# Gate/up blocks that alternate PSUM pairs, ScalarE tables asked for ahead, and a second PSUM home for the second normalisation's tiles

## The diff under test

Three things are changed in the program, and the tables are reordered in a few places around them.

1. `gu_bank` gives the banks of a gate/up block. The first three blocks in program order, (0,0), (1,0) and (0,1), keep their pairs. From the third chunk step on the pair is 1-b instead of b, so that (1,1) goes to the pair of (1,0) and all later blocks follow in turn. TensorE waits for the product before the last one at each block; at (1,1) it waited for the last one.
2. ScalarE gets steps `table`: an activation on a tiny tile, Exp ahead of the second attention, and Silu ahead of each feed-forward stage's first Silu.
3. The second normalisation's tiles 0 to 3 go to banks 5 and 1 in turn instead of bank 5 alone, and a transpose waits for the remainder of the tile before the last one.

Beside that, the gate/up products in the last unit are issued in two halves of six matmuls, `idle` moves to memory that stays its own for the whole program, and some neighbouring steps change places.

```diff
         POOL_FIRST = [
-            ("ln", 0, ("a", 2, 7)), ("q", 0, (0, 1)), ("q", 0, (1, 1)), ("q_out", 0, 0), ("q_out", 0, 1),
-            ("k_rot", 0, 0), ("q", 0, (2, 1)), ("q_out", 0, 2), ("q", 0, (3, 1)),
+            ("ln", 0, ("a", 2, 7)), ("q", 0, (0, 1)), ("q", 0, (1, 1)), ("q_out", 0, 0), ("k_rot", 0, 0),
+            ("q_out", 0, 1), ("q", 0, (2, 1)), ("q_out", 0, 2), ("q", 0, (3, 1)),
         ]
         ACT_FIRST = [
-            ("ln", 0, ("c", 2, 6)), ("ln", 0, ("c", 2, 7)), ("q_out", 0, 0), ("q_out", 0, 1), ("k", 0, 0),
+            ("table", 0, 0), ("ln", 0, ("c", 2, 6)), ("ln", 0, ("c", 2, 7)), ("q_out", 0, 0), ("q_out", 0, 1),
...
@@ PE_LAST: products of gate/up in halves
-            ("gu", 0, (0, 1, 0)), ("ln", 0, ("t", 3, 7)), ("gu", 0, (0, 1, 1)), ("gu", 0, (1, 0, 0)),
-            ("gu", 0, (1, 0, 1)),
+            ("pv", 0, (3, 3)), ("gu", 0, (0, 1, 0, 0)), ("y", 0, 3), ("ln", 0, ("t", 3, 6)),
+            ("gu", 0, (0, 1, 0, 1)), ("ln", 0, ("t", 3, 7)), ("gu", 0, (0, 1, 1, 0)), ("gu", 0, (0, 1, 1, 1)),
...
@@ ACT_LAST
-            ("t", 0, (3, 0)), ("ln", 0, ("c", 3, 4)), ("t", 0, (3, 1)), ("silu", 0, 0), ("t", 0, (3, 2)),
+            ("t", 0, (3, 0)), ("ln", 0, ("c", 3, 4)), ("t", 0, (3, 1)), ("table", 0, 1), ("silu", 0, 0),
@@ def ln_bank
             if n == 1 and t < TB:
-                return bank[5]
+                return bank[1 if t % 2 else 5]
@@ PE_A
-            ("ln", 1, 0), ("t", 1, 2), ("pv", 1, 1), ("t", 1, 3), ("ln", 1, 1), ("ln", 1, 2), ("pv", 1, 2),
+            ("ln", 1, 0), ("t", 1, 2), ("ln", 1, 1), ("pv", 1, 1), ("t", 1, 3), ("ln", 1, 2), ("pv", 1, 2),
@@ ACT_A
-            ("o", 0, 0), ("norm", 1, 1), ("v", 1, 0), ("s", 1, 2), ("s", 1, 3), ("norm", 1, 2), ("norm", 1, 3),
+            ("o", 0, 0), ("norm", 1, 1), ("v", 1, 0), ("s", 1, 2), ("s", 1, 3), ("table", 0, 1), ("norm", 1, 2),
...
+        def gu_bank(i, b, j):
+
+            first = isinstance(i, int) and (i == 0 or (i, b) == (1, 0))
+            return bank[2 * (b if first else 1 - b) + j]
...
+            def table(silu_next):
+
+                act.activation(idle[:], mhalf[:, :, 0], ACT.Silu if silu_next else ACT.Exp)
...
@@ TensorE, transposes of the second normalisation
-                        pe.wait_ge(*((a_min, NT) if t < TB else (a_ptl, NT)))
-                        need(pe, ln_lo, NT + t if t < TB else 0)
+                        if t < TB:
+                            pe.wait_ge(*((a_lo, 4) if t % 2 else (a_min, NT)))
+                        else:
+                            pe.wait_ge(a_ptl, NT)
@@ TensorE, gate/up blocks of a feed-forward stage
-                        if isinstance(i, int) and i == 1:
-                            if b == 0:
-                                continue
-                            pe.wait_ge(f_zd, done)
-                        else:
-                            pe.wait_ge(f_zd, done - 1)
+                        if isinstance(i, int) and i == 1 and b == 0:
+                            continue
+                        pe.wait_ge(f_zd, done - 1)
                         for j in range(2):
-                            gate_up(b, j, i, par, bank[2 * b + j][:], (f_gate, f_up)[j])
+                            gate_up(b, j, i, par, gu_bank(i, b, j)[:], (f_gate, f_up)[j])
```

More of the change, by code:

```diff
@@ L102, in build @@
         mhalf = sb("mhalf", [P, TB, 1])
+        idle = sb("idle", [P, TB])
         small_end = place[0]
@@ L119, in build @@
         ao_lo = sb("ao_lo", [P, NB, SEQ], F32R)
-        idle = sb("idle", [P, TB])
         a_bias = sb("a_bias", [P, 3])
@@ L378, in build @@
         POOL_FIRST = [
-            ("ln", 0, ("a", 2, 7)), ("q", 0, (0, 1)), ("q", 0, (1, 1)), ("q_out", 0, 0), ("q_out", 0, 1),
-            ("k_rot", 0, 0), ("q", 0, (2, 1)), ("q_out", 0, 2), ("q", 0, (3, 1)),
+            ("ln", 0, ("a", 2, 7)), ("q", 0, (0, 1)), ("q", 0, (1, 1)), ("q_out", 0, 0), ("k_rot", 0, 0),
+            ("q_out", 0, 1), ("q", 0, (2, 1)), ("q_out", 0, 2), ("q", 0, (3, 1)),
         ]
         ACT_FIRST = [
-            ("ln", 0, ("c", 2, 6)), ("ln", 0, ("c", 2, 7)), ("q_out", 0, 0), ("q_out", 0, 1), ("k", 0, 0),
-            ("vT", 0, 0), ("v", 0, 0), ("q_out", 0, 2),
+            ("table", 0, 0), ("ln", 0, ("c", 2, 6)), ("ln", 0, ("c", 2, 7)), ("q_out", 0, 0), ("q_out", 0, 1),
+            ("k", 0, 0), ("vT", 0, 0), ("v", 0, 0), ("q_out", 0, 2),
         ]
@@ L421, in build @@
             ("t", 0, (1, 0)), ("s", 0, (2, 1)), ("t", 0, (1, 1)), ("w", 0, 9), ("s", 0, (2, 2)),
-            ("norm", 0, (2, 1)), ("norm", 0, (2, 2)), ("w", 2, 0), ("q_out", 1, 0), ("s", 0, (2, 3)),
+            ("norm", 0, (2, 1)), ("norm", 0, (2, 2)), ("q_out", 1, 0), ("s", 0, (2, 3)), ("w", 2, 0),
             ("pv", 0, (1, 1)), ("norm", 0, (2, 3)), ("s", 0, (3, 0)), ("q_out", 1, 1), ("norm", 0, (3, 0)),
@@ L429, in build @@
         DVE_ZERO = [
-            ("scale", 0, (0, 0)), ("s", 0, (0, 0)), ("scale", 0, (0, 1)), ("q_out", 0, 3), ("s", 0, (0, 1)),
+            ("q_out", 0, 3), ("scale", 0, (0, 0)), ("s", 0, (0, 0)), ("scale", 0, (0, 1)), ("s", 0, (0, 1)),
             ("scale", 0, (0, 2)), ("s", 0, (0, 2)), ("scale", 0, (0, 3)), ("k_rot", 1, 0), ("s", 0, (0, 3)),
@@ L469, in build @@
             ("s", 0, (1, 3)), ("norm", 0, (1, 2)), ("norm", 0, (1, 3)), ("norm", 0, (2, 0)), ("s", 0, (2, 0)),
[2 rows of a table removed]
+            ("ln", 0, ("c", 3, 2)), ("t", 0, (1, 0)), ("t", 0, (1, 1)), ("s", 0, (2, 1)), ("s", 0, (2, 2)),
+            ("norm", 0, (2, 1)), ("norm", 0, (2, 2)), ("norm", 0, (2, 3)), ("pv", 0, (1, 1)), ("s", 0, (2, 3)),
             ("ln", 0, ("c", 3, 3)), ("s", 0, (3, 0)), ("s", 0, (3, 1)), ("norm", 0, (3, 0)), ("gu", 0, 1),
@@ L765, in run_a @@
                     act.wait_ge(f_gate, 1)
-                    silu(0, 0)
+                    silu(0, 0, 0)
+                elif what == "table":
+                    table(t)
                 elif what == "qk":
@@ L794, in run_a, with silu @@
                     act.activation(ao_hi[:, b, :], a_pv_bank(b)[:], ACT.Copy).then_inc(a_oh, 1)
-            def silu(slot, b):
-                act.activation(f_sil[:, slot, :], bank[2 * b][:], ACT.Silu, scale=1.0 / 128.0)\
+            def silu(slot, i, b):
+                act.activation(f_sil[:, slot, :], gu_bank(i, b, 0)[:], ACT.Silu, scale=1.0 / 128.0)\
                    .then_inc(f_silu, 1)
@@ L807, in ffn, with block @@
             def ffn(n):
-                def block(p, slot, b, ups=None, weights=None):
+                def block(p, slot, i, b, ups=None, weights=None):
                     done = NB * NI * n + p
@@ L811, in block @@
                         act.wait_ge(f_gate, done + 1)
-                        silu(slot, b)
+                        silu(slot, i, b)
                     if weights is not None:
@@ L822, in chunk @@
                 def chunk(i, par, last=False):
-                    block(NB * i, 0, 0, NB * i, None if last else (i + 1, 1 - par))
-                    block(NB * i + 1, 1, 1)
+                    block(NB * i, 0, i, 0, NB * i, None if last else (i + 1, 1 - par))
+                    block(NB * i + 1, 1, i, 1)
                 for p, (i, b) in enumerate(FIRST_BLOCKS):
-                    block(p, p % 2, b, 3, (2, 0) if p == 2 else None)
+                    block(p, p % 2, i, b, 3, (2, 0) if p == 2 else None)
                 with act.Fori(1, NI // 2) as q:
@@ L858, in run @@
                     act.wait_ge(f_gate, NB * NI + 1)
-                    silu(0, 0)
+                    silu(0, 0, 0)
+                elif what == "table":
+                    table(arg)
                 elif what == "w":
@@ L1005, in run_a @@
                     dve.wait_ge(f_up, 1)
-                    gated(0, 0)
+                    gated(0, 0, 0)
                 elif what == "y":
@@ L1010, in run_a, with gated @@
                     dve.tensor_tensor(x[:, j, :], a_y_bank(j)[:], x[:, j, :], ALU.add).then_inc(a_res, 1)
-            def gated(slot, b):
-                dve.tensor_tensor(f_z[:, slot, :], bank[2 * b + 1][:], f_sil[:, slot, :], ALU.mult)\
+            def gated(slot, i, b):
+                dve.tensor_tensor(f_z[:, slot, :], gu_bank(i, b, 1)[:], f_sil[:, slot, :], ALU.mult)\
                    .then_inc(f_zd, 1)
@@ L1049, in quantized, with block @@
                        .then_inc(f_qd, 1)
-                def block(p, slot, b, before=None, down=None):
+                def block(p, slot, i, b, before=None, down=None):
                     done = NB * NI * n + p
@@ L1055, in block @@
                         dve.wait_ge(f_up, done + 1)
-                        gated(slot, b)
+                        gated(slot, i, b)
                     if before is not None:
@@ L1063, in chunk @@
                 def chunk(i, par):
-                    block(NB * i, 0, 0, (i - 1, 1), (i, par))
-                    block(NB * i + 1, 1, 1, (i, 0))
+                    block(NB * i, 0, i, 0, (i - 1, 1), (i, par))
+                    block(NB * i + 1, 1, i, 1, (i, 0))
```

(20 more changed lines are left out.)

## What the kernel has to compute

```python
x = x + attn_a(layernorm(x), Wqkv, bqkv, Wo, bo)   # one head of 128, softmax over all 512 keys
x = x + ffn(layernorm(x), w_gate, w_up, w_down)
x = x + attn_b(layernorm(x), wq, wk, wv, wo)       # 32 query heads, 8 KV heads of 128, RoPE, causal
x = x + ffn(layernorm(x), w_gate, w_up, w_down)

def ffn(x, w_gate, w_up, w_down):                  # hidden 512, inner 1376
    xf = x / 128
    inter = silu(xf @ w_gate.T) * (xf @ w_up.T)
    inter_q = trunc(clip(inter * 128, -128, 127))
    return trunc(clip((inter_q @ w_down.T) * 128, -128, 127))
```

## Baseline

| | |
|---|---|
| median of 3 runs | 1167.38 us (1167.37 to 1168.48) |
| profiled execution | 1168.56 us, span 1166.6 us |
| PE busy | 1142.9 us (98%), 5682 matmuls |
| DVE busy | 847.2 us (73%) |
| ACT busy | 660.8 us (57%) |
| POOL busy | 453.8 us (39%) |
| mean granted TensorE clock | 0.994 of full speed |
| chain that ended last | PE 90%, DVE 6%, issue 1%, POOL 1%, ACT 1% |

### One profiled run, no edit

How to read it: one execution, slowest core, us unless ns; L and a number is a source line. 1 busy time by engine, 2 the same in 40 slices (tenths; PEclk the granted TensorE clock), 3 DMA queues, 4 the chain that set the end, 5 groups by cost and what they waited for, 6 DMA issues and landing times.

```text
span 1166.6 us, 18746 instructions
## 1 busy us (share of the span) xinstructions
PE 1142.9 (98%) x5682; PEld 951.6 (82%) x5682; DVE 847.2 (73%) x1998; ACT 660.8 (57%) x1493; POOL 453.8 (39%) x378
## 2 busy tenths in 40 slices
PE   8899999989999999999999999999999999999998
PEld 7678888768888888888888888888888887788886
DVE  7687766987767677677777776767777787767755
ACT  4644342337666766665756765766666677444421
POOL 4424443554333433432632532343343251244422
PEclk9999999999999999999999999999999999999999
DMA  5102211101101100110200110110110010022101
GB/s 176 46 28 82 67 57 39 46 10 46 37 11 37 46 10 18 45 27 0 63 27 0 45 36 9 36 45 9 36 36 18 10 55 1 28 82 80 36 19 55
DMA packets 24665, 45.22 MB, mean 39 GB/s; under 512 B 2864, under 2 KB 3120, under 8 KB 24624
## 3 DMA queue, kind: packets, MB, share of 16 engines
q1 hardware_dynamic: 23760, 43.40, 12.2%
q10 hardware_dynamic: 864, 1.31, 0.3%
HBM read 42.60 MB, written 2.10 MB: 38 GB/s over the span
## 4 chain that ended last, share of the span: by engine, by line
PE 90%; DVE 6%; issue 1%; POOL 1%; ACT 1%; DMA 0%; POOLq 0%; DVEq 0%; ACTq 0%
PE bank L1214 18%; PE bank L1216 18%; PE bank L1215 18%; PE bank L1222 16%; PE bank L1225 8%; PE bank L1466 6%; PE bank L1371 2%; PE bank L1370 2%; DVE xn_tmp L956 1%; PE bank L1235 1%; DVE stats L950 1%; PE bank L1442 1%; DVE xn_lo L962 1%; POOL rstd L638 1%; DVE f_off L1025 1%
## 5 line engine op out<-in xcount | busy, mean ns | idle before, releaser
L899 ACT ACTIVATE prob<-prob,nmax 128x128 f32<-128x128 f32 (+3 forms) x256 | 142.7, 557 | 65.9 <-DVE nmax L1174 65.7
L697 POOL TENSOR_TENSOR rq_cos<-rq_cos,rq_sin 128x512 f32<-128x512 f32 x64 | 82.7, 1293 | 202.7 <-DVE rq_sin L1153 202.6
L650 POOL TENSOR_TENSOR f_val<-f_val,f_sgn 128x512 f32<-128x512 f32 x59 | 76.3, 1294 | 183.5 <-DVE f_val L1030 183.5
L846 ACT ACTIVATE prob<-prob,rec 128x128 f32<-128x128 f32 (+3 forms) x256 | 137.4, 553 | 4.3 <-DVE rec L1198 4.2
L1214 PE MATMUL bank<-xn_hi,wgu_lo 128*128 128x512 f32 x352 | 137.6, 391 | 1.9 <-DVE f_z L1013 1.9
L1182 DVE TENSOR_TENSOR pt_lo<-bank,pt_hi 128x512 fp32r<-128x512 f32 x160 | 109.9, 688 | 40.7 <-ACT pt_hi L908 39.8
L908 ACT ACTIVATE pt_hi<-bank 128x512 fp32r<-128x512 f32 x160 | 94.4, 590 | 79.0 <-PE bank L1466 78.9
L1216 PE MATMUL bank<-xn_hi,wgu_hi 128*128 128x512 f32 x352 | 137.1, 389 | 0.0
L1215 PE MATMUL bank<-xn_lo,wgu_hi 128*128 128x512 f32 x352 | 137.0, 389 | 0.0
L1214 PE MATMUL bank<-xn_hi,wq_lo 128*128 128x512 f32 x256 | 105.1, 411 | 0.8 <-DVE xn_lo L962 0.8
L1174 DVE CUSTOM_DVE_ANT_0 prob<-bank,tab_m 128x256 f32<-128x256 f32 (+2 forms) x192 | 104.6, 545 | 0.3 <-issue 0.3
(11 more groups left out here) (147 smaller groups left out, 2938.5 us busy)
## 6 DMA issues: line engine op xcount, KB each, us to landing
raw<-weights SPq DMA_DIRECT2D x149, 256.0 KB, 2.7
out<-x SPq DMA_DIRECT2D x7, 256.0 KB, 2.0
x<-x ACTq DMA_DIRECT2D x4, 256.0 KB, 5.6
x<-x SPq DMA_DIRECT2D x4, 256.0 KB, 5.5
tab_q<-rope SPq DMA_DIRECT2D x1, 512.0 KB, 3.9
tab_m<-masks SPq DMA_DIRECT2D x1, 384.0 KB, 4.4
raw<-weights ACTq DMA_DIRECT2D x1, 256.0 KB, 6.0
a_bo<-bo SPq DMA_DIRECT2D x1, 256.0 KB, 7.7
```

What stands on the lines that cost most here:

```text
L697: pool.tensor_tensor(rq_cos[:, h % 2, :], rq_cos[:, h % 2, :], rq_sin[:, h % 2, :], ALU.add).then_inc(q_sum, 1)
L846: act.activation(prob[k % 2][:, h, 0:w], prob[k % 2][:, h, 0:w], ACT.Copy, scale=rec[:, k, h:h + 1]).then_inc(norm_done, 1)
L899: act.activation(prob[k % 2][:, h, 0:w], prob[k % 2][:, h, 0:w], ACT.Exp, bias=nmax[:, k, h:h + 1], scale=-1.0, accum_out=esum[:, k, h:h + ...
```

## On the chip

About level: a run takes 0.4% less time than it did.

The changed kernel takes 1162.29 us (median of 5 runs, 1161.19 to 1164.51) against 1167.38 us: the ratio is 0.996, with a 95% interval of 0.9947 to 0.9972. The profiled execution took 1164.51 us with a span of 1162.7 us and a mean granted TensorE clock of 0.994, the same clock as the profiled execution of the kernel before (1168.56 us). Between these two executions, at equal mean clock, the difference is 4.05 us; the medians differ by 5.09 us.

What follows compares the result with a forecast made beforehand. The prediction took TensorE to bound the kernel, busy 1142.9 us of a 1166.6 us span, with gains only at seams between stages. Its terms, 1.9 + 1.3 + 1.4 = 4.6 us, gave 1162.8 us, between 1160.6 and 1165.3.

Steps and rivals of the forecast that it cites:

- all 1.9 us of the wait for `f_z` go: Block (1,1) of both feed-forward stages: with its own pair, TensorE's 1.9 us wait all goes and the loop keeps it.
- the chain is shorter by 1.3 us: First Exp of the second attention: loading its table (1.28 us) ahead shortens the chain before TensorE's 1.85 us wait by 1.3.
- two banks for the second normalisation remove about 1.4 us: Second normalisation: transposes at 59.04 us start 1.46 us late for one bank; two banks remove about 1.4 us.
- the tenth or two that the prediction allowed it: Tail of the first attention: VectorE, nearly always busy there, may take back one or two tenths of a us.
- nothing of the two Silu loads: The two Silu table loads: no wait of TensorE stands behind them, so no gain was expected.
- splitting the last unit's products may add some tenths: Last unit: splitting its products may add some tenths of a us to the gain.
- the rival it named: First attention's tail and last unit: late VectorE or ScalarE, new 2 us waits, 1167.5 us; within 0.2% 0.12, slower 0.03.
- The predicted 4.6: Whole kernel: summed gain at three seams, 1.9 + 1.3 + 1.4 = 4.6 us.

## Looking back

### Why the prediction was right, and where its terms were off

The prediction gave 1162.8 us, between 1160.6 and 1165.3, and faster; measured were 1162.29 us. The main cause is the one it named: TensorE bounds the kernel, and idle time of TensorE at the seams between stages was taken away. Its busy time stayed (1142.9 us before, 1142.3 after), the span shrank by 3.9 us, and the long loops kept what the seams gave. The largest part is the removed wait for the product `f_z` at the fourth gate/up block, (1,1), of the two feed-forward stages, 2.4 us; the second is the other PSUM bank in the first attention's tail, 1.74 us. That the number came out so close is in part luck: no term of the sum had the right size, and the errors cancelled.

Point by point, at equal clock:

- It said that all 1.9 us of the wait for `f_z` go and that the loop keeps them: right in kind, too small. With the alternating pairs alone each stage got 1.20 us faster, 2.4 together. The step that failed is taking the listed wait as its cost. In the profile matmuls overlap (0.39 us long, with modelled ends, and 0.23 apart), a listed wait begins only where the last one ends, and the first after it is followed later; each wait of 0.95 us cost 1.2.
- It said that with the Exp table loaded ahead the chain is shorter by 1.3 us: the step missed. The changed kernel gained 0.57 us there, the table alone 0.78. The load had been covering GpSimd's subtraction. With the load gone that ran beside VectorE's row minimum, which took 0.92 us instead of 0.28, and TensorE waits for that minimum. With the subtraction moved to VectorE the minimum took 0.27 us and the seam gave 1.30 us. The 0.2 us between 0.78 and 0.57 are, by the trace, a late sum of GpSimd behind its reordered steps; no run tests that alone.
- On that collision, the Trainium skill, "SBUF — State Buffer", section "SBUF: two separate sides", says that VectorE and GpSimd share one port pair under an exclusive lock, which a VectorE instruction with two SBUF inputs also needs against a GpSimd instruction that reads SBUF, and that the later one blocks fully. By that rule, the trace agrees: the minimum and the subtraction each read two SBUF tensors, and the minimum, which started 0.49 us later, ended 0.15 us behind GpSimd's subtraction in the changed kernel (0.14 with the table alone).
- On the load, the Trainium skill, "ScalarE: Activation LUTs", section "What ACT_TABLE_LOAD costs", gives about 1283 ns for the load and 1380 ns more for a drain. The traces show 1.28 us for the load, which agrees. In the kernel before, the activation ahead of the load ended 0.02 us before it (at 257.96, the load is at 257.98), and the Exp began 0.01 us behind it, so no drain is seen here, and the measurement decides. What the seam gave back without the load and without the collision was 1.30 us.

```profile
257.33 0.63 ACT L889 ACTIVATE qT_hi<-rq_cos 128x512 fp32r<-128x512 f32 x1 [2.72 <-POOL rq_cos L697]
...
259.27 0.40 ACT L899 ACTIVATE prob<-prob,nmax 128x128 f32<-128x128 f32 x1
```

- It said that two banks for the second normalisation remove about 1.4 us: 1.74 us at equal clock, found by leaving the early Silu load out of the changed kernel. This holds the reordered steps of that tail too. With the second bank, its waits and one moved transpose alone the same product came 2.54 us earlier, but that execution ran the tail at the full clock. Whether VectorE took back the tenth or two that the prediction allowed it in that tail, no run tells.
- It expected nothing of the two Silu loads, as TensorE has no wait behind them: true of the place they left, but not of the place one went to. The load in the first attention pushed ScalarE's normalised probabilities and the copy behind them; TensorE's transposes started 0.24 us later and its wait for the copy was 0.43 instead of 0.25 us. Without that load the kernel was 0.43 us ahead from there on. The early load ahead of the second feed-forward stage is in every run of the changed kernel, so no run prices it.
- It said that splitting the last unit's products may add some tenths: the wrong sign. Six matmuls issued earlier took away a listed wait of 0.69 us, which gained 1.00 us, and opened one of 1.34 us for the last normalised tile, which cost 1.39; put back, the last part was 0.4 us faster. Of the rival it named, that reordered steps open new waits of some 2 us each, this is the one that came.

The terms now add to 2.4 + 0.57 + 1.74 - 0.43 - 0.4 = 3.9 us, which is the difference of the two spans. The predicted 4.6 was near it because 0.8 us of underestimate (the wait for `f_z` and the bank) stood against 0.7 us of overestimate (the Exp table) and two unseen losses of 0.4 us. The profiled executions, both at a mean clock of 0.994, differ by 4.05 us, and seven runs of the kernel before at that clock took 1168.26 to 1168.73 us. The medians differ by 5.09 us, and the rest goes at least in part with the granted clock: the four other runs of the changed kernel had 0.996 to 0.999 and took 1163.03 to 1161.19 us. The mean clock doesn't fix the time, though: at 0.997 fourteen runs of the kernel before took 1165.62 to 1167.48 us (median 1166.92), and the two of the changed kernel, 1162.05 and 1162.29, lie 4.75 us below that median. Whether the change makes low stretches rarer or these five runs met fewer stays open; the kernel before was between 0.994 and 0.998 in 33 runs.

### What to carry to other kernels

Where one engine is busy for 98% of the span and its loops show no wait, as here, look at its waits at the seams, and price each with the start times of its instructions and not with the listed idle time alone. Before taking a table load or another wait off the path, look at what other engines did meanwhile: that work can land beside the next step. Moving filler work ahead of one wait takes it from the next, so ask which of the two is longer (here it gained 1.00 us at one and lost 1.39 at the other).

### What the runs showed of the hardware that was not expected

- Executions of the same program met different numbers of stretches at the low clock: the mean clock of the changed kernel was 0.994 to 0.999 over five runs. A missing stretch was worth 1.29 us (between 8 and 16 us of the span) and 0.97 us (behind 256 us), on a kernel whose single effects are 0.4 to 2.4 us. In the first attention's tail a missing one was worth only 0.8 us (the same product at 61.38 instead of 62.18, in two kernels that both have the second bank), because TensorE at the full clock came sooner and waited 0.67 us.
- A row minimum of 128x128 on VectorE, from two SBUF tensors, took 0.27 to 0.28 us alone and 0.92 to 0.93 us beside a GpSimd subtraction of 1.26 to 1.27 us.
